# Cross-attention and a quantised feed-forward layer: the feed-forward part as a software pipeline over blocks of 128 tokens

## The diff under test

The attention part stays. In the feed-forward part every engine runs one plain loop, in which a tile holds steps of several blocks. The banks are given out anew: gate quarters in banks 6, 5, 0, 7, up quarters in 2, 4, 5, 2, Wo in 1, the transposed x in 6, the transposed hidden halves in 3 and 5, down in 3. Wo is split into a float32r high part and a rest, and so is the attention output of each block (high part by a ScalarE copy, rest by a GpSimd subtraction), and the product is three float32r passes. Scaled x is written by ScalarE, with minus mean times deviation from GpSimd. GpSimd also takes the products for the gate, up and down scales and the mean-square steps (add, multiply, add eps, power). On VectorE the second half of the hidden rows is quantised in the next tile, and residual and output come behind the maxima. The diff below is cut: old lines that stand in the kernel above are left out, and what stays in each function but for its indices.

```diff
...
+at_hi = ffn("at_hi", [P, 2, HPG, P], F32R)
+at_lo = ffn("at_lo", [P, 2, HPG, P], F32R)
+xr_sb = ffn("xr_sb", [P, 2, D], F32)
 lnw_sb = ffn("lnw_sb", [P, F], F32)
-at_sb = ffn("at_sb", [P, 2, HPG, P], F32)
...
+    GATE_AT = (6, 5, 0, 7)
+    UP_AT = (2, 4, 5, 2)
+    WO_AT, XT_AT, HT_AT, DOWN_AT = 1, 6, (3, 5), 3
+    def project_out(i):
...
+        pe.wait_ge(s["f_atl"], i + 1)
+        pe.wait_ge(s["f_wol"], HPG)
         after(pe, s["f_x1ok"], i)
         for c in range(HPG):
...
+            for at, w in ((at_hi, wo_hi), (at_hi, wo_lo), (at_lo, wo_hi)):
+                last = nc.tensor.matmul(banks[:, WO_AT, :], at[:, i % 2, c, :], w[:, c, :],
+                                        start=(c == 0 and at is at_hi and w is wo_hi),
+                                        stop=(c == HPG - 1 and at is at_lo))
         last.then_inc(s["f_wo"], 1)
...
+    def transpose_quantised(i):
...
         pe.wait_ge(s["f_xq"], i + 1)
...
+        after(pe, s["f_silu"], FQ * (i - 1) + 1)
         for c in range(DB):
...
+            last = nc.tensor.transpose(bf[XT_AT][:, c * P:(c + 1) * P], xq_sb[:, c * P:(c + 1) * P],
+                                       ident_bf[:])
         last.then_inc(s["f_xqt"], 1)
...
+    def wide_product(bank, w, q, ready):
+        for c in range(DB):
+            last = nc.tensor.matmul(banks[:, bank, :], xq_t[:, c, :], w[:, c, q * 512:(q + 1) * 512],
+                                    start=(c == 0), stop=(c == DB - 1))
+        last.then_inc(s[ready], 1)
+    def gate(i, q):
...
+        if q == 0:
+            pe.wait_ge(s["f_xqt_put"], i + 1)
+        elif q == 1:
+            after(pe, s["f_hqt_put"], 2 * (i - 1))
+        else:
+            after(pe, s["f_silu"], FQ * (i - 1) + q + 1)
+        wide_product(GATE_AT[q], gate_t, q, "f_gate")
+    def up(i, q):
...
+        if q == 2:
+            pe.wait_ge(s["f_silu"], FQ * i + 2)
+        else:
+            after(pe, s["f_h"], (FQ * i, FQ * (i - 1) + 2, 0, FQ * i + 1)[q])
+        wide_product(UP_AT[q], up_t, q, "f_up")
+    def transpose_hidden(i, half):
...
+        pe.wait_ge(s["f_hq"], 2 * i + half + 1)
+        if half == 0:
+            after(pe, s["f_out"], i)
+        else:
+            pe.wait_ge(s["f_h"], min(FQ * (i + 1) + 3, FQ * NTT))
+        for c in range(FB // 2):
+            n = half * (FB // 2) + c
+            last = nc.tensor.transpose(bf[HT_AT[half]][:, c * P:(c + 1) * P], hq_sb[:, n * P:(n + 1) * P],
+                                       ident_bf[:])
+        last.then_inc(s["f_hqt"], 1)
+    def down(i, half):
...
+        pe.wait_ge(s["f_hqt_put"], 2 * i + half + 1)
+        for c in range(half * FB // 2, (half + 1) * FB // 2):
+            last = nc.tensor.matmul(banks[:, DOWN_AT, :], hq_t[:, c, :], down_t[:, c, :],
...
+    def tile(i):
+        gate(i, 0)
+        gate(i, 1)
+        up(i, 0)
+        up(i, 1)
+        gate(i, 2)
+        gate(i, 3)
+        up(i, 2)
+        transpose_hidden(i - 1, 0)
+        up(i, 3)
+        project_out(i + 2)
+        transpose_hidden(i - 1, 1)
+        down(i - 1, 0)
+        transpose_quantised(i + 1)
+        down(i - 1, 1)
+    for i in range(-2, NTT + 1):
+        tile(i)
...
+    def split_attn(i):
...
+        after(act, s["f_wo"], i - 1)
+        nc.scalar.copy(at_hi[:, i % 2, :, :], attn_t[:, :, rows_at(i)]).then_inc(s["f_ath"], 1)
+    def normal_tile(i):
...
+        act.wait_ge(s["f_rs"], 4 * (i + 1))
+        after(act, s["f_xn2"], i)
+        nc.scalar.activation(xm_sb[:], x1_sb[:, i % 4, :], ACT.Identity, bias=frstd[:, i % 2, 1:2],
+                             scale=frstd[:, i % 2, 0:1]).then_inc(s["f_xn"], 1)
...
+    def silus(i, q):
...
         if q == 0:
...
+            act.wait_ge(s["f_gsc"], 2 * (i + 1))
         act.wait_ge(s["f_gate"], FQ * i + q + 1)
         after(act, s["f_h"], FQ * i + q - 1)
...
+    def tile(i):
+        silus(i, 0)
+        silus(i, 1)
+        round_hidden(i - 1, 1)
+        normal_tile(i + 1)
+        silus(i, 2)
+        silus(i, 3)
+        squares(i, 0)
+        save_hq(i - 1, 0)
+        squares(i, 1)
+        save_hq(i - 1, 1)
+        split_attn(i + 3)
+        save_xq(i + 1)
+        round_hidden(i, 0)
+    for i in range(-3, NTT + 1):
+        tile(i)
...
+    def product_scales(i):
...
+        v = [sc[:, i % 4, n:n + 1] for n in range(12)]
+        pool.wait_ge(s["f_clip"], i + 1)
+        nc.gpsimd.tensor_tensor(v[GSC], v[CLIP], w_step[:, 0:1], ALU.mult).then_inc(s["f_gsc"], 1)
+        nc.gpsimd.tensor_tensor(v[USC], v[CLIP], w_step[:, 1:2], ALU.mult).then_inc(s["f_gsc"], 1)
+    def down_scale(i):
...
+        v = [sc[:, i % 4, n:n + 1] for n in range(12)]
+        pool.wait_ge(s["f_hclip"], i + 1)
+        nc.gpsimd.tensor_tensor(v[DSC], v[HCLIP], w_step[:, 2:3], ALU.mult).then_inc(s["f_dsc"], 1)
+    def f_deviation(i):
...
+        mean, var = fmom[:, i % 2, 0:1], fmom[:, i % 2, 1:2]
+        rs, neg = frstd[:, i % 2, 0:1], frstd[:, i % 2, 1:2]
         pool.wait_ge(s["f_var"], i + 1)
...
+        after(pool, s["f_xn"], i - 1)
+        nc.gpsimd.tensor_tensor(neg, mean, minus_one[:], ALU.mult).then_inc(s["f_rs"], 1)
+        nc.gpsimd.tensor_tensor(rs, var, ln_eps[:], ALU.add).then_inc(s["f_rs"], 1)
+        pool.wait_ge(s["f_rs"], 4 * i + 2)
+        nc.gpsimd.tensor_tensor(rs, rs, minus_half[:], ALU.pow).then_inc(s["f_rs"], 1)
+        pool.wait_ge(s["f_rs"], 4 * i + 3)
+        nc.gpsimd.tensor_tensor(neg, neg, rs, ALU.mult).then_inc(s["f_rs"], 1)
...
+    def h_deviation(i):
...
+        ms = sc[:, i % 4, MS:MS + 1]
+        pool.wait_ge(s["f_sq"], 2 * (i + 1))
+        nc.gpsimd.tensor_tensor(ms, sums[:, i % 4, 0:1], sums[:, i % 4, 1:2], ALU.add).then_inc(s["f_ms"], 1)
+        pool.wait_ge(s["f_ms"], 3 * i + 1)
+        nc.gpsimd.tensor_tensor(ms, ms, one_f[:], ALU.mult).then_inc(s["f_ms"], 1)
+        pool.wait_ge(s["f_ms"], 3 * i + 2)
+        nc.gpsimd.tensor_tensor(ms, ms, rms_eps[:], ALU.add).then_inc(s["f_ms"], 1)
+        pool.wait_ge(s["f_ms"], 3 * i + 3)
+        nc.gpsimd.tensor_tensor(ms, ms, minus_half[:], ALU.pow).then_inc(s["f_hr"], 1)
+    def low_attn(i):
...
+        pool.wait_ge(s["f_ath"], i + 1)
+        after(pool, s["f_wo"], i - 1)
+        nc.gpsimd.tensor_tensor(at_lo[:, i % 2, :, :], attn_t[:, :, rows_at(i)],
+                                at_hi[:, i % 2, :, :].bitcast(F32), ALU.subtract).then_inc(s["f_atl"], 1)
+    def tile(i):
+        down_scale(i - 1)
+        f_deviation(i + 1)
+        weigh_hidden(i, 0)
+        weigh_hidden(i, 1)
+        product_scales(i + 1)
+        weigh_hidden(i, 2)
+        weigh_hidden(i, 3)
+        h_deviation(i)
+        low_attn(i + 3)
+    for i in range(-3, NTT + 1):
+        if i == 0:
+            pool.wait_ge(s["f_lnw_in"], 16)
+        tile(i)
...
+    def add_residual(i):
...
+        if i == 0:
+            dve.wait_ge(s["norm_done"], B)
+        dve.wait_ge(s[f"f_x{i % 2}"], 16 * (i // 2 + 1))
         dve.wait_ge(s["f_wo"], i + 1)
...
+        nc.vector.tensor_tensor(x1_sb[:, i % 4, :], banks[:, WO_AT, :], xr_sb[:, i % 2, :],
                                 ALU.add).then_inc(s["f_x1ok"], 1)
         dve.wait_ge(s["f_x1ok"], i + 1)
...
+    def scale_x(i):
...
+        v = [sc[:, i % 4, n:n + 1] for n in range(12)]
         dve.wait_ge(s["f_xn"], i + 1)
         nc.vector.tensor_reduce(v[AMAX], xm_sb[:], AX_X, ALU.max,
...
+    def gate_hidden(i, q):
...
+    def hidden_scales(i):
...
+        v = [sc[:, i % 4, n:n + 1] for n in range(12)]
         dve.wait_ge(s["f_hr"], i + 1)
...
+    def tile(i):
+        gate_hidden(i, 0)
+        gate_hidden(i, 1)
+        quantise_hidden(i - 1, 1)
+        scale_x(i + 1)
+        gate_hidden(i, 2)
+        gate_hidden(i, 3)
+        quantise_x(i + 1)
+        hidden_maximum(i, 0)
+        hidden_maximum(i, 1)
+        hidden_scales(i)
+        add_residual(i + 2)
+        add_out(i - 1)
+        quantise_hidden(i, 0)
+    for i in range(-2, NTT + 1):
+        tile(i)
...
```

More of the change, by code:

```diff
@@ L388, in _, with load_tile, store_tile @@
                 rows = wo[g * HPG * DH:(g + 1) * HPG * DH, :].rearrange("(c d) n -> d c n", d=DH)
-                sp.dma_start(wo_sb[DH * g:DH * (g + 1), :, :], rows).then_inc(s["f_const"], 16)
-            sp.dma_start(lnw_sb[:], ln_w.rearrange("(o f) -> o f", o=1).broadcast_to([P, F])
[L391 to L412, removed]
+                sp.dma_start(wo_raw[DH * g:DH * (g + 1), :, :], rows).then_inc(s["f_wo_in"], 16)
+            sp.wait_ge(s["norm_done"], B)
+            def load_tile(i):
+                after(sp, s["f_x1ok"], i - 1)
+                sp.dma_start(xr_sb[:, i % 2, :], x_tok[rows_at(i), :]).then_inc(s[f"f_x{i % 2}"], 16)
+            def store_tile(i):
+                sp.wait_ge(s["f_out"], i + 1)
+                sp.dma_start(out_tok[rows_at(i), :], out_sb[:, i % 2, :]).then_inc(s[f"f_stored{i % 2}"], 16)
+            load_tile(0)
+            load_tile(1)
+            sp.dma_start(lnw_sb[:], ln_w.rearrange("(o f) -> o f", o=1).broadcast_to([P, F])
```

(138 more changed lines are left out.)

219 lines of the change are left out of this document (71 added, 148 removed).

## The program it belongs to

```python
# x [32, 100, 512], ctx [32, 361, 512], mask all true; Wq, Wo 512x512, Wk, Wv 512x128 (16 query heads, 4 kv heads)
x = x + attention(layernorm(x), ctx, ctx, mask, Wq, Wk, Wv, Wo)      # softmax with ALiBi slopes, ends in out @ Wo
x = x + ffn(layernorm(x), w_gate, w_up, w_down, ln_weight)           # 512 -> 2048 -> 512

def activation_quant(x):                                # per token
    s = 127 / clip(max(abs(x), axis=-1), 1e-5)
    return clip(round(x * s), -128, 127) / s
def weight_quant(w):                                    # ternary, one scale per matrix
    s = 1.0 / clip(mean(abs(w)), 1e-5)
    return clip(round(w * s), -1, 1) / s
def bit_linear(x, w):
    return einsum('bsh,oh->bso', activation_quant(x), weight_quant(w))
def ffn(x, w_gate, w_up, w_down, ln_weight):
    h = silu(bit_linear(x, w_gate)) * bit_linear(x, w_up)
    h = ln_weight * (h * rsqrt(mean(h * h, axis=-1) + 1e-6))
    return bit_linear(h, w_down)
```

## The kernel as it stood

| | before |
|---|---|
| median of 3 runs | 1198.68 us (1198.26 to 1202.07) |
| profiled execution, its own time | 1200.01 us |
| its span | 1198.2 us |
| attention ends, first Wo product starts | 743.1 us |
| one steady feed-forward block | 17.05 us |
| busy over the span: TensorE, VectorE, ScalarE, GpSimd | 1036.2, 860.4, 699.5, 446.2 us |
| VectorE's operations of 1 column in a block, each | 0.14 to 0.27 us |
| GpSimd: multiply of 128x512; power, 1 column; product, 1 column | 1.27; 0.55; 0.19 and 0.34 us |

### One profiled run, no edit

How to read it: one execution, slowest core, us unless ns; L and a number is a source line. 1 busy time by engine, 2 the same in 40 slices (tenths; PEclk the granted TensorE clock), 3 DMA queues, 4 the chain that set the end, 5 groups by cost and what they waited for, 6 DMA issues and landing times.

```text
span 1198.2 us, 17626 instructions
## 1 busy us (share of the span) xinstructions
PE 1036.2 (86%) x5938; PEld 664.3 (55%) x5938; DVE 860.4 (72%) x1566; ACT 699.5 (58%) x1238; POOL 446.2 (37%) x407
## 2 busy tenths in 40 slices
PE   3564988799999999999999986699999999999985
PEld 2454977677777777777777752244444444444432
DVE  4456654368888888888888873587788777887783
ACT  3565543277777777777777762255545554555454
POOL 0004321034445555554444454233344334433442
PEclk9666989799999999999999996899999999999998
DMA  8902567755555555555555460001110111011100
GB/s 318 279 34 85 188 238 263 254 180 169 171 166 164 166 170 169 161 168 171 163 166 168 142 174 7 18 18 36 36 36 18 36 36 36 19 36 36 36 19 18
DMA packets 75863, 142.80 MB, mean 119 GB/s; under 512 B 7486, under 2 KB 34878, under 8 KB 75614
## 3 DMA queue, kind: packets, MB, share of 16 engines
q1 hardware_dynamic: 75774, 141.68, 37.7%
HBM read 95.12 MB, written 47.55 MB: 119 GB/s over the span
## 4 chain that ended last, share of the span: by engine, by line
PE 43%; DVE 21%; issue 15%; DMA 6%; ACT 6%; POOL 5%; SPq 4%; DVEq 0%; ACTq 0%; POOLq 0%
PE banks L516 10%; PE banks L555 8%; PE banks L592 6%; PE banks L579 6%; DVE h_sb L1346 5%; PE banks L509 4%; DMA x_sb<-in_x_dram 4%; DVE xm_sb L1310 3%; POOL hw_sb L1052 3%; DVE sc L1354 2%; PE banks L604 2%; PE banks L476 2%; DVE fst L1298 1%; DVE x_sb L1295 1%; ACT silu_sb L930 1%
## 5 line engine op out<-in xcount | busy, mean ns | idle before, releaser
L1237 DVE TENSOR_REDUCE neg_max<-banks 100x2 f32<-100x724 f32 x256 | 233.9, 914 | 102.9 <-PE banks L555 100.0
L1019 POOL TENSOR_TENSOR psum<-probs 128x800 f32<-128x800 f32 x64 | 122.5, 1914 | 260.6 <-PE banks L604 230.0
L1052 POOL TENSOR_TENSOR hw_sb<-h_sb,lnw_sb 128x512 f32<-128x512 f32 x100 | 127.4, 1274 | 208.2 <-DVE h_sb L1346 205.2
L864 ACT ACTIVATE probs<-banks 128x800 f32<-128x800 f32 (+1 forms) x192 | 161.3, 840 | 73.0 <-PE banks L579 72.2
L555 PE MATMUL banks<-k_st,q_st 105*100 105x362 f32 x512 | 141.0, 357 | 9.5 <-DVE neg_max L1237 4.9
L1023 POOL TENSOR_TENSOR psum<-psum,probs 128x800 f32<-128x800 f32 x64 | 121.2, 1893 | 10.2 <-ACT probs L864 1.3
L938 ACT ACTIVATE sq_sb<-h_sb 128x1024 bf16<-128x1024 f32 x50 | 52.9, 1058 | 117.8 <-DVE h_sb L1346 117.8
L684 PE MATMUL banks<-gate_t,xq_t 128*128 128x512 bf16 x400 | 102.8, 379 | 17.0 <-DVE h_sb L1346 15.6
L579 PE MATMUL banks<-q_st,k_st 105*128 105x400 f32 (+1 forms) x384 | 103.0, 349 | 3.9 <-ACT probs L864 3.9
L555 PEld LDWEIGHTS banks<-k_st,q_st 105*100 105x100 f32 x512 | 73.0, 168 | 60.0 <-DVE neg_max L1237 33.3
L1246 DVE RECIPROCAL rden<-banks 128x100 f32<-128x100 f32 x128 | 97.9, 769 | 8.4 <-PE banks L604 8.4
(11 more groups left out here) (139 smaller groups left out, 2016.8 us busy)
## 6 DMA issues: line engine op xcount, KB each, us to landing
q_st<-q_scratch SPq DMA_DIRECT2D x64, 328.1 KB, 3.3
k_st<-k_scratch SPq DMA_DIRECT2D x64, 297.0 KB, 3.6
ctx_sb<-in_ctx_dram SPq DMA_DIRECT2D x64, 256.0 KB, 2.9
q_scratch<-q_hi SPq DMA_DIRECT2D x16, 800.0 KB, 5.5
k_scratch<-k_hi SPq DMA_DIRECT2D x64, 181.0 KB, 2.8
ctx_sb<-in_ctx_dram SPq DMA_DIRECT2D x32, 210.0 KB, 3.5
x_sb<-in_x_dram SPq DMA_DIRECT2D x32, 200.0 KB
q_scratch<-q_lo SPq DMA_DIRECT2D x8, 800.0 KB, 8.5
```

The source lines that it names most:

```text
L864: nc.scalar.activation(probs[0:k, t, 2 * h * QCOL:2 * (h + 1) * QCOL].rearrange("p (g q) -> p g q", g=2), st_bank[0:k, :, 0:QCOL], ACT.Exp ...
L1019: nc.gpsimd.tensor_tensor(psum2[0:TILE_N[0], part], probs[0:TILE_N[0], 0, part], probs[0:TILE_N[0], 1, part], ALU.add).then_inc(s["psum_ha ...
L1052: nc.gpsimd.tensor_tensor(hw_sb[:, part], h_sb[:, k % 2, part], lnw_sb[:, part], ALU.mult).then_inc(s["f_hw"], 1)
L1237: nc.vector.tensor_reduce(neg_max[0:S, h, :, SHIFT_AT + r], sq_bank[0:S, :, 0:KP], AX_X, ALU.max, negate=True).then_inc(s["max_done"], 1)
```

## Forecast, written ahead of the run

Prediction: VectorE's chain of waits bounds the old 17.05 us block, TensorE's issue the new one, plus 0.6 us for GpSimd's interference: 15.2 us. 25 x (17.05 - 15.2) = 46 us, less 2 us: 1155 us, 8 in 10 between 1141 and 1177.

## Measured

New time over old: 0.9359, so faster.

The changed kernel takes 1123.88 us (median of 4 runs, 1119.98 to 1124.21) against 1199.53 us before on the same chips: a ratio of 0.9359, 95% interval 0.9333 to 0.9386, so 75 us less. The profiled execution has a span of 1122.4 us, against 1198.2 us.

A forecast was written before the change was run, and what follows sets the result against it.

The forecast's parts named there:

- TensorE doesn't set the pace before: Old feed-forward blocks: the chain of waits goes through VectorE's instructions, though TensorE is busy 15.68 of 17.05 us.
- The bank waits vanish and the block costs TensorE's issue time: Changed feed-forward blocks: eight banks spread and VectorE steps behind all four gatings leave TensorE's issue time, now about 15.2 us.
- I don't expect the floor; GpSimd's growth costs 0.6 us a block: Feed-forward blocks: GpSimd, grown to about 12 us, stretches VectorE's rounding and quantising; 0.6 us added, giving 15.2 us.
- Floor 14.4 to 14.6 us: Feed-forward block: lowest time from TensorE's issue, about 15.2 us, with Wo falling from 3.65 to an estimated 2.8 us.
- Less 2 us for splitting attention and the longer GpSimd chain before the first block: Before the first feed-forward block: added work costs 2 us, taken off the 46 us gain.
- The way to no gain: Feed-forward blocks: GpSimd's mean-square chain and stretched VectorE steps close a ring near 17.2 us; 1203 us, no own chance given.

## Looking back

### Why the prediction was wrong

The direction held, and so did the account of what limits before and after; one cost was added where it costs nothing, TensorE's floor was set a little high, and the end of the kernel had no term. 1155 us with a range from 1141 was forecast, 1123.9 us came, a gain of 75 us instead of 44.

**The main cause of the 75 us.** Before, a feed-forward block of 128 tokens took 17.05 us and was set by VectorE and its waits, 13.65 us busy and 3.40 us idle; now, at 14.26 us, it is set by TensorE alone, 14.15 us busy. Three parts made it, and each was measured:

| kernel | time | block | TensorE, VectorE busy |
|---|---|---|---|
| before | 1199.5 us | 17.05 us | 15.68, 13.65 us |
| new order and banks alone | 1172.0 us | 16.24 us | 15.19, 15.23 us |
| relief of VectorE alone | 1162.6 us | 15.46 us | 15.18, 11.51 us |
| order, banks and relief, Wo in plain float32 | 1138.5 us | 14.91 us | 14.80, 12.87 us |
| the whole change | 1123.9 us | 14.26 us | 14.15, 12.87 us |

The largest is the relief of VectorE (scaled x to ScalarE, small products to GpSimd): 34 us in the new order, 36 in the old one. The order and banks give 24 to 28 us (less where the relief is already there, as TensorE then fills 15.18 of 15.46 us), cheaper Wo 15 us, and that only on top of the others: with VectorE's work left on it, the new order took 1172.0 us with plain Wo and 1175.3 us with float32r, intervals overlapping.

**"TensorE doesn't set the pace before": right.** With 2.4 us of Wo taken off TensorE the old block stayed at 17.06 us.

**"The bank waits vanish and the block costs TensorE's issue time", the time between the starts of its matmuls: right.** After the change the waits' chain over 180 us is TensorE's to 99%.

**"I don't expect the floor; GpSimd's growth costs 0.6 us a block": the step that failed.** The mechanism was seen rightly and counted wrongly. VectorE's rounding and quantising steps did stretch, by 1.66 us a block, nearly three times the allowance (quantising x went from 427 to 1399 ns). But the stretch belongs to VectorE's sum, not to the block's: 12.87 us busy, with the stretch in it, still fits under 14.26 us. I had put VectorE at 11 to 12 us (its own terms, 13.65 less 1.65 less seven times 0.15 to 0.2, give 10.6 to 10.95, and without the stretch it measured 11.2) and TensorE at 14.4 to 14.6, which left room for the stretch, and then added it to TensorE's floor all the same. A delay on an engine that isn't the limit is compared with its slack and not added. Across 24 blocks these 0.6 us make 14.4 of the 31 us missed. The floor under them, set at 14.6 us where 14.26 was measured, makes another 8, and the rest is the start and the end. That TensorE's time is the block's shows in the changed kernel with Wo in plain float32: TensorE's busy time and the block both grew by 0.65 us, with VectorE at 12.87 us as before.

Two smaller figures: scaled x took 0.84 us longer beside GpSimd's multiplication (1.65 - 0.81), not 1.1, and GpSimd is busy 10.00 us a block now, not 12.

How near it was: with 1.84 us of Wo taken off TensorE the changed kernel took 1107.0 us, a block of 13.5 us with VectorE's lines at the head of the chain. The slack was 0.7 us. With the relief undone VectorE was busy 15.27 us and the block took 16.28, so there its longer steps count.

The Trainium skill, page "SBUF — State Buffer", section "Who interferes with whom", says that copies and `tensor_scalar` in VectorE's two-port modes share a port pair with GpSimd, and that whichever issues second "fully blocks". The traces agree for quantising x: it takes 1.40 us beside a multiplication that began earlier and 0.43 us alone. `tensor_reduce`, which the page says never contends on this chip, has 1215 ns before and 1204 ns after. On the order of issue one row differs: scaled x, 0.81 us with GpSimd nearly idle, took 1.65 us although its recorded start, 1006.43 us, lies before the multiplication's, 1006.52.

**"Floor 14.4 to 14.6 us": slightly high.** It is 14.26 us, and the sum took the upper end, 14.6. Three float32r passes were sized rightly: 12 starts 0.23 us apart are 2.76 us (2.8 forecast), against 3.65 us busy for plain float32, or 3.45 us by spacing (8 records 0.43 us apart). I had put TensorE's issue in the old block at 15.2 us without a working; with the same work, Wo plain, the new order's block is 14.91 us. The Trainium skill, page "FP8 and Floating Point Precision", section "TensorE Precision Notes", counts four passes for a true float32 product. The trace agrees: by the spacing of starts 4 matmuls in 3.45 us are 0.86 us each, against 0.23 us for one float32r pass and 0.216 us for a bfloat16 one of the same size (8 of gate in 1.73 us).

**"Less 2 us for splitting attention and the longer GpSimd chain before the first block": the delay came, and the new order hid it.** The transpose of the first quantised x starts 3.3 us later than before (759.15 against 755.86 us). But the kernel before then made the second block's Wo product, 5.28 us, ahead of the first gate product; the changed one has made it already. So the first gate product starts 0.5 us earlier, at 760.84 us against 761.38.

**The end of the kernel stood in no term.** From the last block's first gate product to the end it is 22.5 us instead of 31.2. Most of that is the new order: with order and banks alone, VectorE still limiting, it is 24.8 us; with the relief alone 29.7 us; with both and plain Wo 23.9 us. The way from that gate product to the transposes of the block's last hidden rows took 19.7 us before, 14.8 us with order and banks alone and takes 13.9 us after the change. The last 1.4 us are TensorE's granted clock: the last down product took 5.22 us before at a mean clock of 0.69 and 5.04 us at 0.72 in the changed kernel with plain Wo, and takes 3.63 us at 1.00 in the changed kernel. Why the clock held there is open: before, it fell while TensorE sat idle for 5.9 us, but with plain Wo it fell after 1.55 us idle, and the changed kernel has 1.56 us.

**The way to no gain, a ring that closes through GpSimd's four-step mean-square chain and holds the block at 17.2 us:** it didn't come. In a block of the changed kernel the chain runs from 1012.06 to 1013.59 us while VectorE is still at the second hidden maximum (until 1014.63), so it is hidden.

### What to carry to other kernels

Add up each engine's busy time for the steady block, with the stretch that shared resources cost it, and take the largest sum, plus the waits of that engine; a stretch is added to the block only where it pushes its own engine above the others. A cheaper operation is worth something only on the engine that limits at that moment: Wo in float32r gave nothing while VectorE limited and 15 us once it didn't, so the order in which such edits are tried decides whether they look useful. In a software pipeline look at the first and last blocks too; here they were 9 of 75 us.

### What the runs showed of the hardware that was not expected

Reordering made VectorE's own work longer: with the same instructions it is busy 15.23 us a block in the new order (order and banks alone) and 13.65 us in the old, as its rounding, scaling and quantising steps now fall beside GpSimd's multiplications. It paid only because 2.4 us of idle time went at once. The granted clock was 0.68 on average within the last 14 us of the old kernel, after 5.9 us in which TensorE sat idle, and that cost 1.6 us on a single 16-matmul product (5.22 against 3.63 us). The idle time alone doesn't decide it: with almost the same one ahead of the last transposes, 1.55 and 1.56 us, the clock fell to 0.50 with Wo in plain float32 and stayed at 1.00 in the changed kernel.
